# Whitening, window attention and a mixture of experts on one core: the attention scores of both halves of a chunk in one product, and the residual added up before the expert stage

## The chip, the cores and the metric

The program runs on one core of one Trainium2 chip. The metric is the device time of one execution in microseconds (us).

## What is computed

The input x has 16 images of 56 x 56 tokens with 64 channels, float32. Cut to what matters, the reference is:

```python
x = whiten(x)                     # per group of 16 channels: covariance over all tokens, 5 Newton steps
t = tokens(x)                     # (16, 3136, 64)
u = ln(t)                         # attention, window of 16 to each side, keys = values = queries = u
s = softmax(u @ window(u) / 8); a = ln(s @ window(u)) * gamma + beta
t = t + a
n = ln(t)                         # mixture of 8 experts, top 2
logits = n @ router_w.T; combine = renormalised top-2 of softmax(logits)
out = n + sum_e combine[e] * (gelu(n @ w1[e] + b1[e]) @ w2[e] + b2[e])
x = t + out
```

So the normalised tokens n enter the result twice: through the experts and, unchanged, as a part of `out`; t enters once more.

## The kernel before

The tokens are worked in G = 56 chunks. A chunk holds 448 tokens of each of two halves of the input (H = 2), seven blocks of 64 queries (NB = 7, BLK = 64), CH = 448. In the channel layout ("paired") the 128 partitions are 64 channels of the one half above 64 of the other, and 448 columns are tokens.

The program has three stages, written by hand for each engine as a fixed order with semaphores between them.

The first stage (to about 100 us) sums up the covariance and works out the whitening matrix.

The middle stage is a software pipeline: in step g each engine works on chunk g (whitening and the first normalisation), on g-1 (its transposition to the channel layout), g-2 (values, scores, exponential), g-3 (the product of probabilities and values, called pv below), g-4 (its normalisation and the residual t) and g-5, g-6 (transposition of n, store to the buffer tn_spill in DRAM, router logits). The `step` functions of the engines are this order; the first steps are unrolled, the rest is a loop over seven steps, which VectorE (DVE), ScalarE (ACT), TensorE (PE), GpSimd (POOL) and the queue of SP each turn by themselves. What matters around the change:

- ScalarE, in this order: centred input xt_s (L459), logits (L468), square of y (L474), copy of y (L477), the keys of chunk g-1 from PSUM to `keys_t` (L482), square of pv (L487), values (L493), copy and store of n (L505, L507), the exponential of the scores (L517), and the logarithm and power of the three normalisations of the step (L522, L524).
- VectorE: the sum of both squares (L737, waits for L487), statistics of t (L747 to L756, read from `resid`), one to three pieces of the routing, the end of the normalisations (L771 to L775, wait for ScalarE's power), x normalised (L780), seven products for t_s (L786, one a block), n (L794) and a small part of it (L796).
- TensorE: bias and whitening product of chunk g (L942, L944, L947, wait for xt_s), transposition of g-1 (L934, L927), pv (L1029, waits for t_s and the exponential), values (L1041), transposition of n, the mask (L1058) and the scores (L1063), the transposition of the next x and the router.
- The scores are two products a block, one a half: 64 partitions of keys by 64 queries, read from the same tile `keys_t`, in two banks by half.
- GpSimd: adds beta to yb (L418) and adds t_s and yb into `resid` (L426).

The last stage runs 56 chunks through the experts, four pairs of experts (j = 0 to 3) each: first layer (L1094), GELU on ScalarE (L546), the routing weights spread (L1104), VectorE's gate (L843), second layer into p2 (L1115, L1119). The sum of the experts for chunk g-1 is transposed back (L934) from the tile y3. VectorE writes y3 in `together` (L878): p2 plus the rows of n, which the SP queue has loaded once more from tn_spill into the room of t_s (`rows`, L319). `finish` (L883) adds `resid`, which holds t. High and low parts of n for the first layer come from a second load of tn_spill (L325, L559, L817).

## Time and profile before

| | us |
|---|---|
| median of 3 runs | 1190.85 |
| lowest, highest | 1187.67, 1198.36 |
| the profiled execution | 1198.36 |
| its span, first to last instruction | 1196.5 |
| TensorE busy in the span | 1115.0 |
| VectorE busy | 913.3 |
| ScalarE busy | 614.6 |
| GpSimd busy | 146.7 |

All durations of the rows come from the profiled execution. "Idle before" is the time an engine stood still ahead of an instruction, and the name behind the arrow is what ended it. TensorE's matmuls overlap, so the start of the next group tells more than a duration. A float32 product is shown as two records. TensorE's clock has two levels, 2.4 GHz (granted 1.0) and 1.2 GHz (0.5); over the span the mean granted is 0.942.

### The profile page before, as it was taken

How to read it: one execution, taken by the hardware profiler on the slowest of the kernel's cores; microseconds unless marked ns; L12 is line 12 of the kernel's file. 1: busy time of each engine (PE TensorE's matmuls, PEld its weight loads, DVE VectorE, ACT ScalarE, POOL GpSimd, SP SyncE). 2: the span in 40 equal slices, each digit the busy share in tenths (PEclk: the TensorE clock that was granted, in tenths of full speed). 3: DMA queues.
4: the chain of work that ended last, by engine and by line, in shares of the span. 5: the costliest groups of instructions: out<-in, count | busy, mean ns of one | idle time of the engine just before them, and what ended most of it. 6: DMA issues, size and time to landing. Idle time of an engine off the chain costs nothing.

```text
span 1196.5 us, 29077 instructions
## 1 busy us (share of the span) xinstructions
PE 1115.0 (93%) x9550; PEld 748.8 (63%) x9550; DVE 913.3 (76%) x2575; ACT 614.6 (51%) x975; POOL 146.7 (12%) x173
## 2 busy tenths in 40 slices
PE   7958999989899898989869999999999999999998
PEld 6836777777777777777655455555555555555553
DVE  6943678877777787878768877777787777777775
ACT  0015566656556565656435555555555555555553
POOL 6021222222222222222210000000000000000000
PEclk9957999999989898989759999999999999999999
DMA  9501121211211111211111222222222222222222
GB/s 291 195 22 27 48 60 50 61 48 46 61 44 51 47 54 47 54 47 35 37 54 39 69 69 68 68 68 69 69 69 69 69 68 68 68 69 69 69 69 47
DMA packets 136171, 78.69 MB, mean 66 GB/s; under 512 B 112416, under 2 KB 134176, under 8 KB 135344
## 3 DMA queue, kind: packets, MB, share of 16 engines
q1 hardware_dynamic: 127040, 64.78, 20.9%
q10 hardware_dynamic: 8064, 12.85, 2.9%
q0 software_dynamic: 1008, 0.43, 0.2%
q14 instruction: 41, 0.34, 0.1%
q8 instruction: 18, 0.29, 0.1%
HBM read 52.33 MB, written 25.69 MB: 65 GB/s over the span
## 4 chain that ended last, share of the span: by engine, by line
PE 64%; DVE 22%; ACT 5%; issue 5%; SPq 2%; DMA 1%; DVEq 0%; POOL 0%; ACTq 0%; POOLq 0%
PE p L1119 16%; PE p L1094 15%; PE p L1104 9%; DVE t_s L786 5%; PE p L1029 5%; PE p L1063 4%; PE p L934 3%; PE p L1041 3%; DVE sm L737 2%; PE p L927 2%; ACT prob L517 2%; DVE st L747 2%; PE p L1115 2%; DVE xn_s L780 2%; PE p L1058 2%
## 5 line engine op out<-in xcount | busy, mean ns | idle before, releaser
L546 ACT ACTIVATE arena<-p,b_s 128x896 f32<-128x896 f32 x224 | 225.4, 1007 | 245.9 <-PE p L1094 245.2
L843 DVE TENSOR_TENSOR arena<-arena,p 128x896 f32<-128x896 f32 x224 | 242.9, 1084 | 93.0 <-PE p L1104 89.8
L1119 PE MATMUL p<-arena,w_s 128*64 128x448 f32 x896 | 215.7, 560 | 0.3 <-DVE arena L843 0.3
L1094 PE MATMUL p<-thl,w_hi 128*128 128x448 f32 x448 | 165.0, 450 | 0.5 <-DVE thl L817 0.5
L1104 PE MATMUL p<-arena,selector 128*128 128x448 bf16 x448 | 124.7, 360 | 3.5 <-DVE arena L843 3.0
L1094 PE MATMUL p<-thl,w_lo 128*128 128x448 f32 x448 | 127.6, 366 | 0.0
L1104 PEld LDWEIGHTS p<-arena,selector 128*128 128x128 bf16 x448 | 25.5, 97 | 161.6 <-issue 116.1
L737 DVE TENSOR_REDUCE sm<-sq 128x14 f32<-128x896 f32 (+1 forms) x59 | 61.3, 1039 | 81.3 <-ACT sq L487 59.3
L1094 PEld LDWEIGHTS p<-thl,w_hi 128*128 128x128 f32 x448 | 85.8, 192 | 21.4 <-issue 1.0
L418 POOL TENSOR_TENSOR yb<-yb,bet 128x448 f32<-128x448 f32 x56 | 59.2, 1058 | 317.4 <-DVE xn_s L780 317.4
L1094 PEld LDWEIGHTS p<-thl,w_lo 128*128 128x128 f32 x448 | 84.9, 190 | 7.3
L1063 PEld LDWEIGHTS p<-arena 64*96 64x96 f32 x1568 | 72.8, 165 | 22.2 <-issue 22.2
L517 ACT ACTIVATE prob<-p 96x896 f32<-96x896 f32 x56 | 51.1, 913 | 62.4 <-PE p L1063 62.4
L1063 PE MATMUL p<-arena 64*96 64x64 f32 x1568 | 80.5, 252 | 0.0
L786 DVE SCALAR_TENSOR_TENSOR t_s<-p,sm,gam 128x64 f32<-128x64 f32 x392 | 80.0, 276 | 0.1
L474 ACT ACTIVATE sq<-p 128x455 f32<-128x455 f32 x56 | 30.8, 550 | 90.9 <-PE p L947 90.9
L1119 PEld LDWEIGHTS p<-arena,w_s 128*64 128x64 f32 x896 | 49.4, 135 | 44.4 <-issue 34.3
L1029 PE MATMUL p<-v_s,prob 96*64 96x65 f32 x1568 | 64.4, 239 | 12.3 <-DVE t_s L786 9.4
L426 POOL TENSOR_TENSOR resid<-t_s,yb 128x448 f32 (+1 forms) x56 | 59.4, 1060 | 98.7 <-DVE comb L796 98.3
L1029 PEld LDWEIGHTS p<-v_s,prob 96*64 96x64 f32 x1568 | 58.2, 152 | 17.4 <-issue 17.0
L493 ACT ACTIVATE v_s<-p 96x896 f32<-96x896 f32 x56 | 51.2, 915 | 27.1 <-PE p L1041 27.1
L817 DVE TENSOR_TENSOR thl<-arena,thl 64x896 fp32r<-64x896 f32 x56 | 60.8, 1085 | 1.7
(174 smaller groups left out, 1817.5 us busy)
## 6 DMA issues: line engine op xcount, KB each, us to landing
tn_spill<-tnt_s ACTq DMA_DIRECT2D x56, 224.0 KB, 2.0
arena<-tn_spill SPq DMA_DIRECT2D x56, 224.0 KB, 3.4
t_s<-tn_spill SPq DMA_DIRECT2D x56, 224.0 KB, 2.5
arena<-in_x_dram SPq DMA_DIRECT2D x112, 96.0 KB, 2.1
out_dram<-arena SPq DMA_DIRECT2D x112, 96.0 KB, 1.8
resid<-in_x_dram SPq DMA_DIRECT2D x6, 1568.0 KB, 13.2
resid<-in_x_dram SPq DMA_DIRECT2D x6, 384.0 KB, 7.1
arena<-in_x_dram SPq DMA_DIRECT2D x112, 16.0 KB, 2.0
```

The lines of the kernel that those rows point to most:

```text
L426: v.tensor_tensor(resid[:, bass.ds(q * CH, CH)].rearrange("p (b c) -> p b c", b=NB), t_s[:, sl], yb[:, cq, :, 0:C], ALU.add).then_inc(s_t2, 1)
L517: a.activation(prob[:, :, :], p34[0:KEYS, :, 0:CH], ACT.Exp, scale=SCALE).then_inc(s_p, 1)
L546: a.activation(hid[:, j % 2, :].rearrange("p (h n) -> p h n", h=H), (p34 if j % 2 == 0 else p56)[:, :, 0:CH], ACT.Gelu, bias=b1_s[:, j:j + ...
L737: v.tensor_reduce(sm[:, 0, of, :], sq[:, of, :, 0:C], AX.X, ALU.add).then_inc(s_red, 1)
L786: last = v.scalar_tensor_tensor(t_s[:, sl3, b, :], o_s[:, b, 0:C], sm[:, 9, 1, b:b + 1], gam1[:, :], ALU.mult, ALU.mult)
L817: v.tensor_tensor(thl[64:128, c], tn_in[:, c].rearrange("p (h n) -> p h n", h=H), thl[0:64, c].bitcast(f32), ALU.subtract).then_inc(s_lo, 1)
L843: v.tensor_tensor(gated[:, j % 2, :].rearrange("p (h n) -> p h n", h=H), hid[:, j % 2, :].rearrange("p (h n) -> p h n", h=H), p01[:, :, 0: ...
L1029: last = t.matmul(p7[64 * half:64 * half + 64, cell * (C + 1):(cell + 1) * (C + 1)], prob[:, h, b * BLK:(b + 1) * BLK], v_s[:, b, h, :], s ...
L1063: last = t.matmul(p34[0:KEYS, h, b * BLK:(b + 1) * BLK], keys_t[r, at_b:at_b + KEYS], keys_t[r, at_b + WIN:at_b + WIN + BLK], start=False, ...
L1094: last = t.matmul(bank[:, h, 0:CH], w[:, 128 * j:128 * (j + 1)], thl[:, c, h, :], start=(k == 0), stop=(k == 1))
L1104: last = t.matmul(p01[:, h, 0:CH], selector[:, (4 * h + j) * 128:(4 * h + j + 1) * 128], ct_s[:, c, :], start=True, stop=True)
L1119: last = t.matmul(p2[64 * h:64 * h + 64, 0:CH], w2_s[:, j, :], gated[:, j % 2, h * CH:(h + 1) * CH], start=False, stop=(j == 3))
```

## The change

Five things change.

1. Scores. `keys_t` gets one row of 480 columns for each of the seven places of a chunk, with its own 16 columns of the neighbours at each end. A new tile `qry` holds the queries of three chunks as seven blocks of 128 columns: the queries of the upper half in the first 64 columns on the upper 64 partitions, those of the lower half in the others on the lower, and zeros elsewhere. A block's scores are one product of 128 partitions: 96 keys by 128 query columns. The scores lie block by block in the two banks, and so do `prob` and the mask (512 and 384 columns).
2. ScalarE copies the two edges of 16 columns to the neighbours' rows, then the keys, then the queries of each half. TensorE's waits for the last of them have the new semaphore s_xnts. GpSimd clears `qry` before the middle stage.
3. ScalarE's exponential of the scores stands behind the logarithm and the power.
4. GpSimd adds yb onto t_s in place, and a step later t_s + tn_s into `resid`, which so holds t + n (semaphore s_res). VectorE reads t from t_s, not from `resid`.
5. In the last stage the load of the rows goes, with `together` on VectorE; ScalarE copies p2 to y3 behind its second GELU.

The instructions of ScalarE in one step of the middle stage, before (p is a PSUM bank, arena the room that holds keys_t and qry):

```order
L474 ACTIVATE sq<-p 128x455 [waits norm_var,y]
L477 ACTIVATE yb<-p 128x455 [waits tn,t2]
L482 ACTIVATE arena<-p 128x448 [waits scores,xn_t]
L487 ACTIVATE sq<-p 128x455 [waits norm_var,pv]
L493 ACTIVATE v_s<-p 96x14x64 [waits pv,v]
L505 ACTIVATE tnt_s<-p 128x448 [waits logits,tn_t]
L507 DMA tn_spill<-tnt_s 128x448 [waits tn_t_copied]
L517 ACTIVATE prob<-p 96x896 [waits scores]
L522 ACTIVATE sm<-sm 128x21 [waits norm_var]
```

And of the change:

```order
L470 ACTIVATE sq<-p 128x455 [waits norm_var,y]
L473 ACTIVATE yb<-p 128x455 [waits tn,t2]
L482 ACTIVATE arena<-p 128x16 [waits scores,xn_t]
L484 ACTIVATE arena<-p 128x16
L485 ACTIVATE arena<-p 128x448
L488 ACTIVATE arena<-p 64x7x64 x2
L494 ACTIVATE sq<-p 128x455 [waits norm_var,pv]
L500 ACTIVATE v_s<-p 96x14x64 [waits pv,v]
L512 ACTIVATE tnt_s<-p 128x448 [waits logits,tn_t]
L514 DMA tn_spill<-tnt_s 128x448 [waits tn_t_copied]
L524 ACTIVATE sm<-sm 128x21 [waits norm_var]
L531 ACTIVATE prob<-p 96x896 [waits scores]
```

Four copies more stand between the copy of y and the square of pv, and the exponential has moved behind the logarithm (L524) and the power (L526, not in the shown rows).

TensorE at the end of the same step, before (the values' transposition, that of n, mask and scores):

```order
L1041 MATMUL p<-eye,arena 96x128 [waits v_copied,keys_copied]
L1041 MATMUL p<-eye,arena 96x128 x6
L934 MATMUL p<-eye,tn_s 128x128 [waits xt_copied,tn]
L934 MATMUL p<-eye,tn_s 128x128 x2
L927 MATMUL p<-eye,tn_s 64x64 x2
L1058 MATMUL p<-outside,eye_h 96x448 [waits probs,keys_copied]
L1058 MATMUL p<-outside,eye_h 96x448
L1063 MATMUL p<-arena 96x64 x14
```

And of the change:

```order
L1038 MATMUL p<-eye,arena 96x128 [waits v_copied,keys_copied]
L1038 MATMUL p<-eye,arena 96x128 x6
L934 MATMUL p<-eye,tn_s 128x128 [waits xt_copied,tn]
L934 MATMUL p<-eye,tn_s 128x128 x2
L927 MATMUL p<-eye,tn_s 64x64 x2
L1055 MATMUL p<-outside,eye_h 96x512 [waits probs,keys_and_queries_copied]
L1058 MATMUL p<-arena 96x128 x4
L1055 MATMUL p<-outside,eye_h 96x384
L1058 MATMUL p<-arena 96x128 x3
```

Fourteen score products of 64 columns have become seven of 128, which wait for the queries' copy as well.

The diff, cut to its core:

```diff
@@ -156,7 +156,9 @@
         x2 = carve(at, [4, CH])
-        keys_t = carve(at, [WIN + CPI * CH + WIN])
+        keys_t = carve(at, [7, CH + 2 * WIN])
+        qry = carve(at, [3, NB, H * BLK])
@@ -181,7 +183,7 @@
         v_s = sb("v_s", [KEYS, NB, H, C + 1])
-        prob = sb("prob", [KEYS, H, CH])
+        prob = sb("prob", [KEYS, NB, H * BLK])
         sq = sb("sq", [128, 2, NB, C + 1])
@@ -214,16 +214,15 @@
         s_red, s_xn = sem("pv_squares_summed"), sem("xn")
-        s_xnt, s_kts = sem("xn_t"), sem("keys_copied")
+        s_xnt, s_kts, s_xnts = sem("xn_t"), sem("keys_copied"), sem("keys_and_queries_copied")
         s_vt, s_vs, s_s, s_p, s_o = sem("v"), sem("v_copied"), sem("scores"), sem("probs"), sem("pv")
...
         s_t2, s_tn, s_mr = sem("t2"), sem("tn"), sem("mean_scaled")
-        s_tnt, s_tnts, s_l, s_ls = sem("tn_t"), sem("tn_t_copied"), sem("logits"), sem("logits_copied")
+        s_res, s_tnt, s_tnts, s_l, s_ls = sem("resid"), sem("tn_t"), sem("tn_t_copied"), sem("logits"), sem("logits_copied")
         s_sp = [sem(f"spilled{i}") for i in range(3)]
...
         s_ti = [sem(f"tn_in{i}") for i in range(2)]
-        s_tr = [sem(f"tn_rows_in{i}") for i in range(2)]
         s_hi, s_lo, s_cs, s_cpt = sem("tn_hi"), sem("tn_lo"), sem("comb_steps"), sem("comb_parts")
@@ -314,18 +313,12 @@
-            def rows(g, c):
-                wait(sp, s_y3s, g - 1)
-                sp.dma_start(tn_rows[:, c, :], spill[g]).then_inc(s_tr[c], 16)
             def step3(g, c, has):
...
                                  spill[g].rearrange("(h p) n -> p h n", h=H)).then_inc(s_ti[c], 16)
-                    if not isinstance(g, int):
-                        rows(g, c)
                 if has(2):
@@ -338,9 +331,6 @@
             sp.wait_ge(s_s, G)
-            sp.wait_ge(s_t2, G)
-            for c in range(2):
-                rows(c, c)
             with sp.Fori(1, G // 2) as i:
@@ -407,8 +397,9 @@
             pool.wait_ge(s_prep, 1)
-            v.memset(keys_t[:, 0:WIN], 0.0)
-            v.memset(keys_t[:, WIN + CPI * CH:], 0.0).then_inc(s_zero, 1)
+            v.memset(qry, 0.0)
+            v.memset(keys_t[:, 0, 0:WIN], 0.0)
+            v.memset(keys_t[:, 6, WIN + CH:], 0.0).then_inc(s_zero, 1)
@@ -423,8 +414,13 @@
                         wait(pool, s_tn, q)
-                    v.tensor_tensor(resid[:, bass.ds(q * CH, CH)].rearrange("p (b c) -> p b c", b=NB), t_s[:, sl],
-                                    yb[:, cq, :, 0:C], ALU.add).then_inc(s_t2, 1)
+                    v.tensor_tensor(t_s[:, sl], t_s[:, sl], yb[:, cq, :, 0:C],
+                                    ALU.add).then_inc(s_t2, 1)
+                if has(4):
+                    q, sl = g - 4, SLOT2[prv(c, 4)]
+                    wait(pool, s_tn, q + 1)
+                    v.tensor_tensor(resid[:, bass.ds(q * CH, CH)], t_s[:, sl].rearrange("p b c -> p (b c)"),
+                                    tn_s[:, sl].rearrange("p b c -> p (b c)"), ALU.add).then_inc(s_res, 1)
@@ -433,7 +429,7 @@
-            walk(pool, step, 7, G, 4, after)
+            walk(pool, step, 7, G, 5, after)
@@ -479,7 +475,18 @@
                     wait(act, s_s, q - 1)
-                    a.activation(keys_t[:, WIN + cq * CH:WIN + (cq + 1) * CH], p2[:, 0:CH], ACT.Copy).then_inc(s_kts, 1)
+                    if isinstance(q, int) and q == 0:
+                        act.wait_ge(s_zero, 2)
+                    if cq < 6:
+                        a.activation(keys_t[:, cq + 1, 0:WIN], p2[:, CH - WIN:CH], ACT.Copy)
+                    if cq > 0:
+                        a.activation(keys_t[:, cq - 1, WIN + CH:], p2[:, 0:WIN], ACT.Copy)
+                    a.activation(keys_t[:, cq, WIN:WIN + CH], p2[:, 0:CH], ACT.Copy).then_inc(s_kts, 1)
+                    for h in range(H):
+                        r = slice(64 * h, 64 * h + 64)
+                        last = a.activation(qry[r, SLOT2[cq], :, 64 * h:64 * h + 64], p2[r, 0:CH].rearrange("p (b q) -> p b q", b=NB), ACT.Copy)
+                    last.then_inc(s_xnts, 1)
                 if has(3):
@@ -510,11 +517,6 @@
                     a.activation(top[:, 3, :], top[:, 2, :], ACT.Exp).then_inc(s_gexp, 1)
-                if has(2):
-                    q = g - 2
-                    wait(act, s_s, q + 1)
-                    a.activation(prob[:, :, :], p34[0:KEYS, :, 0:CH], ACT.Exp, scale=SCALE).then_inc(s_p, 1)
                 lo, hi = norms(has)
@@ -522,6 +524,12 @@
                     a.activation(sm[:, 7, lo:hi, :], sm[:, 6, lo:hi, :], ACT.Exp, scale=-0.5).then_inc(s_r, 1)
+                if has(2):
+                    q = g - 2
+                    wait(act, s_s, q + 1)
+                    a.activation(prob[:, :, :].rearrange("p b q -> p (b q)"),
+                                 p34[0:KEYS].rearrange("p a n -> p (a n)")[:, 0:NB * H * BLK], ACT.Exp, scale=SCALE).then_inc(s_p, 1)
@@ -562,6 +570,10 @@
                         gelu(g, c, j)
+                if has(1):
+                    wait(act, s_l2, 4 * g)
+                    wait(act, s_tt, g - 1)
+                    a.activation(y3, p2[:, 0:CH], ACT.Copy).then_inc(s_y3s, 1)
                 if has(0):
@@ -742,9 +754,8 @@
                     wait(dve, s_t2, g - 3)
-                    t4 = resid[:, bass.ds((g - 4) * CH, CH)].rearrange("p (b c) -> p b c", b=NB)
                     for b in range(NB):
-                        last = v.bn_stats(st[:, b, :], t4[:, b, :])
+                        last = v.bn_stats(st[:, b, :], t_s[:, sl4, b, :])
                     last.then_inc(s_v, 1)
@@ -781,7 +792,7 @@
                 if has(3):
-                    wait(dve, s_t2, g - 4)
+                    wait(dve, s_res, g - 4)
                     for b in range(NB):
@@ -789,9 +800,10 @@
                 if has(4):
+                    wait(dve, s_res, g - 5)
                     wait(dve, s_tnt, g - 5)
                     v.scalar_tensor_tensor(sm[:, 3, 2, :], sm[:, 0, 2, :], -0.5, sm[:, 9, 2, :], ALU.mult, ALU.mult).then_inc(s_mr, 1)
-                    v.tensor_tensor(tn_s[:, sl4], t4, sm[:, 9, 2, :].unsqueeze(2).to_broadcast([128, NB, C]), ALU.mult)
+                    v.tensor_tensor(tn_s[:, sl4], t_s[:, sl4], sm[:, 9, 2, :].unsqueeze(2).to_broadcast([128, NB, C]), ALU.mult)
                     wait(dve, s_mr, g - 3)
@@ -859,23 +871,11 @@
                             ct_copy(g + 1, 1 - c)
-                        if j == 1 and has(1):
-                            together(g - 1, 1 - c)
                         gate(g, c, j)
...
                 elif has(1):
-                    together(g - 1, 1 - c)
                     finish(g - 1, 1 - c)
-            def together(q, cq):
-                wait(dve, s_l2, 4 * q + 4)
-                wait(dve, s_tt, q)
-                if isinstance(q, int):
-                    wait(dve, s_tr[cq], 16 * (q // 2 + 1))
-                else:
-                    wait(dve, s_tr[cq], 16 * (cur["fin"] + 1))
-                v.tensor_tensor(y3, p2[:, 0:CH], tn_rows[:, cq, :], ALU.add).then_inc(s_y3s, 1)
@@ -1000,7 +1000,7 @@
                     wait(pe, s_tnts, q + 1)
-                    wait(pe, s_kts, min(g - 1, G) if isinstance(g, int) else g - 1)
+                    wait(pe, s_xnts, min(g - 1, G) if isinstance(g, int) else g - 1)
                     wait(pe, s_ls, q)
@@ -1015,7 +1015,7 @@
                     wait(pe, s_xn, q + 1)
-                    wait(pe, s_kts, q)
+                    wait(pe, s_xnts, q)
                     wait(pe, s_ls, g - 5)
@@ -1027,19 +1027,16 @@
                             last = t.matmul(p7[64 * half:64 * half + 64, cell * (C + 1):(cell + 1) * (C + 1)],
-                                            prob[:, h, b * BLK:(b + 1) * BLK], v_s[:, b, h, :], start=True, stop=True)
+                                            prob[:, b, 64 * h:64 * h + 64], v_s[:, b, h, :], start=True, stop=True)
                     last.then_inc(s_o, 1)
...
                     wait(pe, s_vs, q)
-                    if isinstance(q, int) and q == 0:
-                        pe.wait_ge(s_zero, 2)
                     for b in range(NB):
-                        at_b = cq * CH + b * BLK
                         last = t.transpose(p56[0:KEYS, b // 4, (b % 4) * 128:(b % 4 + 1) * 128],
-                                           keys_t[:, at_b:at_b + KEYS], eye[:, :])
+                                           keys_t[:, cq, b * BLK:b * BLK + KEYS], eye[:, :])
                     last.then_inc(s_vt, 1)
@@ -1052,16 +1049,15 @@
-                    wait(pe, s_kts, q + 2 if has(1) else q + 1)
+                    wait(pe, s_xnts, q + 2 if has(1) else q + 1)
                     wait(pe, s_p, q)
-                    for h in range(H):
-                        t.matmul(p34[0:KEYS, h, 0:CH], eye_h[0:KEYS, 0:KEYS], outside[:, 0:CH], start=True, stop=False)
-                    for b in range(NB):
-                        at_b = cq * CH + b * BLK
-                        for h in range(H):
-                            r = slice(64 * h, 64 * h + 64)
-                            last = t.matmul(p34[0:KEYS, h, b * BLK:(b + 1) * BLK], keys_t[r, at_b:at_b + KEYS],
-                                            keys_t[r, at_b + WIN:at_b + WIN + BLK], start=False, stop=b == NB - 1)
+                    for k, blocks in enumerate((range(4), range(4, NB))):
+                        t.matmul(p34[0:KEYS, k, 0:128 * len(blocks)], eye_h[0:KEYS, 0:KEYS], outside[:, 0:128 * len(blocks)],
+                                 start=True, stop=False)
+                        for b in blocks:
+                            last = t.matmul(p34[0:KEYS, k, (b % 4) * 128:(b % 4 + 1) * 128],
+                                            keys_t[:, cq, b * BLK:b * BLK + KEYS], qry[:, SLOT2[cq], b, :],
+                                            start=False, stop=b == blocks[-1])
                     last.then_inc(s_s, 1)
```

## Rows read from the trace of the kernel before

**Rows 1.** Busy time of each engine in three stretches: middle stage, drain, last stage
```profile
core 0: us, PE busy (x) PEld busy (x) DVE busy (x) ACT busy (x) POOL busy (x), PEclk, DMA share, GB/s
126.40:570.00 443.60, 414.07 (x5243) 334.85 (x5243) 348.52 (x1536) 260.69 (x545) 103.82 (x98) 0.95 0.18 51
570.00:632.00 62.00, 46.95 (x384) 36.12 (x385) 42.99 (x177) 22.51 (x45) 9.61 (x10) 0.61 0.13 42
632.00:1176.00 544.00, 541.48 (x3024) 286.38 (x3023) 436.25 (x718) 299.41 (x327) 0.00 (x0) 1.00 0.27 68
```

**Rows 2.** Line L942 between 126 and 571 us: durations in ns, first and last start
```profile
L942 PE MATMUL p<-bet_rows,ones_h x50: 353/367/562, 126.4 to 570.0; 128*128 128x455 bf16 x50
```

**Rows 3.** The same table for fifteen plain steps and for the one behind a turn
```profile
126.40:254.70 128.30, 122.23 (x1606) 99.16 (x1607) 101.18 (x458) 79.08 (x166) 31.80 (x30) 1.00 0.20 55
...
329.40:341.40 12.00, 11.77 (x108) 9.34 (x109) 8.09 (x36) 5.50 (x12) 2.08 (x2) 0.64 0.06 20
```

**Rows 4.** Timeline of a steady step, TensorE: start us, duration us, what, [idle before, releaser]
```profile
349.87 0.37 PE L942 MATMUL p<-bet_rows,ones_h 128*128 128x455 bf16 x1 [0.20 <-ACT xt_s L459]
...
353.06 0.97 PE L1041 MATMUL p<-eye,arena 128*96 128x128 f32 x7
...
355.06 1.41 PE L1063 MATMUL p<-arena 64*96 64x64 f32 x28
...
358.40 0.37 PE L942 MATMUL p<-bet_rows,ones_h 128*128 128x455 bf16 x1 [0.20 <-ACT xt_s L459]
```

**Rows 5.** The same step, ScalarE
```profile
351.66 0.54 ACT L477 ACTIVATE yb<-p 128x455 f32<-128x455 f32 x1
352.09 0.55 ACT L482 ACTIVATE arena<-p 128x448 f32<-128x448 f32 x1
353.17 0.55 ACT L487 ACTIVATE sq<-p 128x455 f32<-128x455 f32 x1 [0.52 <-PE p L1029]
...
356.51 0.91 ACT L517 ACTIVATE prob<-p 96x896 f32<-96x896 f32 x1 [0.23 <-PE p L1063]
357.33 0.21 ACT L522 ACTIVATE sm<-sm 128x21 f32<-128x21 f32 x1
...
357.71 0.63 ACT L459 ACTIVATE xt_s<-p,neg_mean 128x448 f32<-128x448 f32 x1
```

**Rows 6.** The same step, VectorE
```profile
353.82 1.09 DVE L737 TENSOR_REDUCE sm<-sq 128x14 f32<-128x896 f32 x1 [1.06 <-ACT sq L487]
...
356.68 0.17 DVE L756 SCALAR_TENSOR_TENSOR sm<-sm 128x7 f32<-128x7 f32 x1
...
357.82 0.18 DVE L771 TENSOR_TENSOR sm<-sm 128x21 f32<-128x21 f32 x1 [0.35 <-ACT sm L524]
```

**Rows 7.** Groups of ScalarE's instructions, 126 to 570 us: busy us, mean ns
```profile
L468 ACT ACTIVATE logits<-p 128x56 f32<-128x56 f32 x50 | 10.7, 215 | 0.0
```

**Rows 8.** Timeline of a step in which VectorE turns its loop
```profile
324.83 1.09 DVE L737 TENSOR_REDUCE sm<-sq 128x14 f32<-128x896 f32 x1 [2.66 <-issue]
...
328.13 0.17 DVE L756 SCALAR_TENSOR_TENSOR sm<-sm 128x7 f32<-128x7 f32 x1
328.33 0.22 ACT L522 ACTIVATE sm<-sm 128x21 f32<-128x21 f32 x1 [1.88 <-DVE sm L756]
...
329.42 0.56 PE L942 MATMUL p<-bet_rows,ones_h 128*128 128x455 bf16 x1 [2.20 <-ACT xt_s L459]
```

**Rows 9.** Timeline of the drain, the first of two such steps
```profile
589.96 0.17 DVE L771 TENSOR_TENSOR sm<-sm 128x14 f32<-128x14 f32 x1 [3.10 <-ACT sm L524]
...
592.17 1.79 PE L1029 MATMUL p<-v_s,prob 96*64 96x65 f32 x28 [1.84 <-DVE t_s L786]
```

**Rows 10.** Timeline of a chunk of the last stage
```profile
820.69 0.97 PE L1119 MATMUL p<-arena,w_s 128*64 128x448 f32 x4
...
821.90 0.96 ACT L559 ACTIVATE thl<-arena 64x896 fp32r<-64x896 f32 x1
...
822.79 0.49 PE L934 MATMUL p<-eye,arena 128*128 128x128 f32 x3
```

5 lines of the change are left out of this document (2 added, 3 removed).

## The prediction

> **What bounds the kernel now.** I read the windows by stage first. The middle stage (whitening, attention and routing, 56 chunks) runs from about 100 to 600 us, the last stage (the experts) from 632 us to the end. In the last stage TensorE is busy 541.48 of 544 us [rows 1]: it is the bound there, and work moved between the other engines counts only if it makes TensorE wait. In the middle stage it is busy 414.07 of 443.60 us, so something else closes the cycle.
>
> One line marks the step: the bias product L942, 50 times from 126.4 to 570.0 us [rows 2], so 49 steps in 443.6 us. Fifteen undisturbed ones take 128.30 us, 8.55 us each [rows 3]. If 39 steps cost that, 443.6 - 39 x 8.55 leaves 110.1 us for five pairs of 22.0 us: one step in which VectorE turns its loop, and one behind it in which TensorE's granted clock is lower (a mean of 0.64 over 329.4 to 341.4 us, against 1.00 [rows 3]).
>
> The timeline of a steady step shows the cycle. On TensorE it goes from L942 at 349.87 to the next at 358.40, 8.53 us, with a wait of only 0.20 us for the centred input xt_s [rows 4]. On ScalarE the reader is to see where the queue is free: the keys' copy L482 at 352.09 is followed by the square L487 only at 353.17, since that waits for attention's product. The next to look at is the end: the exponential L517 at 356.51, right when the scores come in, then the logarithm L522, the power, and xt_s at 357.71 [rows 5]. VectorE's reduction L737 starts 0.65 us after that square, its last variance step L756 comes 2.86 us later, and L771 waits for ScalarE [rows 6]. So two paths arrive within half a microsecond of each other: scores to exponential to xt_s, and square to VectorE to logarithm. Before the change the second has some slack: L756 ends at 356.85 and the logarithm is taken at 357.33.
>
> **The change, part by part: ScalarE's queue in the middle stage.** Ahead of the square of the attention product now stand two copies of 16 columns and two of 448 columns on 64 rows. Neither exists in this trace. For the wide ones the nearest row is the keys' copy: 0.55 us long, and copies in a row start 0.43 us apart (351.66 to 352.09) [rows 5]. For the narrow ones it is the copy of 56 columns, 0.215 us [rows 7]; less the 0.11 us by which neighbours overlap (0.54 - 0.43), 0.1 us each. From 352.09 on: 0.2 for the narrow ones, 3 x 0.43 for the keys and the two query halves, so the square can start at 353.58 instead of 353.17. Only 0.41 of 1.06 us shows; the rest lies in the wait for the product.
>
> The Trainium skill, ScalarE: Activation LUTs, section "What ACT_TABLE_LOAD costs", gives an activation with immediate scale 186 ns plus 0.833 ns per column, neighbours overlapping by some 93 ns. That would be 559 ns and 466 ns apart for 448 columns, against 550 and 430 in the trace, and by it the square would come 0.1 us later than I say.
>
> **The order of exponential and logarithm.** With the square at 353.58, the reduction starts at 354.23 and L756 at 357.09. In the turn step, where the logarithm waits for exactly this, it follows L756 by 0.20 us (328.13 to 328.33 [rows 8]): 357.29. Logarithm and power take 0.38 us (357.33 to 357.71 in rows 5), so the exponential of the scores, which now stands behind them, starts at 357.67 instead of 356.51. Exponential 0.82 us (356.51 to 357.33): xt_s at 358.49. From xt_s to L942 0.69 us (357.71 to 358.40): the next L942 at 359.18. The step is 359.18 - 349.87 = 9.31 us, and this closes on itself: nothing in it depends on the old arrival of the product. Against 8.55 us that is +0.76, times 39: **+29.6 us**.
>
> **The turn steps.** There the exponential had long been done when the logarithm came (L522 waited 1.88 us for L756 [rows 8]); behind the logarithm, its 0.82 us less almost nothing is added: 328.33 + 0.38 + 0.82 + 0.69 = 330.22 for L942 instead of 329.42, +0.80 x 5 = **+4.0 us**. In the slow-clock steps behind them TensorE takes 12.00 us for what it does in 8.5 [rows 3]: the extra copies lie beside its slower products, the logarithm comes before the scores, and what the order gains (0.38) the longer scores take. I count 0, with 0.5 either way.
>
> **The scores.** 28 records on 64 rows become 14 on 128 rows. The old ones take 1.41 us; seven records with the same 96-column weights and 128 moving columns (L1041) take 0.97 [rows 4], so 14 take up to 1.94, +0.53 us: done at 357.0. The exponential cannot start before 357.67 anyway; the wait for the logarithm hides it. Were that cover gone, it would cost 0.5 x 56 = 28 us. The mask product keeps its 896 columns. TensorE also waits for the query halves before the scores, which are copied by 353.7, while the scores come at 355.
>
> The Trainium skill, TensorEngine Tiling (Array Packing), section "Theoretical Speedup", speaks against this part: with a contraction of 64 rows, two row tiles side by side give up to twice the speed, and this is given up. Doubled, the scores would take 2.82 us and end at 357.9, 0.2 us past the cover, 39 x 0.25 = 10 us more than my sum; the trace's records say less.
>
> **The start.** In the six steps before 126.4 us the same is added at a lower clock, where more of it is hidden: between 0 and 6 x 0.76 = 4.6, I take the middle, **+2.3 us**. The clearing of 2688 columns on GpSimd falls where that engine idles.
>
> **The drain of the pipeline (570 to 632 us).** Here the new order helps: VectorE's L771 waited 3.10 us for the power behind the exponential, and after it TensorE's attention product waited 1.84 us for t_s [rows 9]. With the logarithm first both go; next late is the exponential itself. Two such steps, 2 x 1.84 less 2 x 0.35 for longer scores: **-3.0 us** (bounds 0 and -3.7).
>
> **GpSimd.** Two additions per chunk become three, 1.06 us each (103.82 us for 98 [rows 1]): 3.2 of 9.3 us. The second has to be there for the statistics at about 355.5; it starts right after tn as before. The third comes behind it, and its readers (the slot of t_s, one step later) have 4 us. Cost 0. If VectorE had to wait for it, up to 1.06 us per step.
>
> **The last stage.** The reload of the rows and VectorE's addition go, and ScalarE gets a copy of 448 columns between its second and third GELU. TensorE's second layer starts at 820.69 and lasts 0.97, and its transposes, which need the copy, come at 822.79; ScalarE's own neighbour there, L559, starts at 821.90 [rows 10]. A copy at 821.75 ends at 822.30: 0.5 us of slack. L559 starts 0.4 us later, the third GELU hardly at all. Gain 0, since TensorE does not wait there; if the slack were wrong, up to 0.55 x 56 = 31 us lost.
>
> **Sum.** 29.6 + 4.0 + 0 + 2.3 - 3.0 = +32.9 us. The profiled execution took 1198.36 us for a span of 1196.5; it would take 1231. It is the slowest of the three runs, so on their median of 1190.85 us I forecast **1224 us**. For the ends: if copies do not overlap and a narrow one costs 0.215, the queue is 0.6 us longer (0.23 + 3 x 0.12), the step 9.9 and the total 1247. If the copies hide wholly, L756 ends at 356.85, the logarithm comes at 356.88, L942 at 358.77: 8.90 us, +0.35 x 39 + 3.3 = 17, so 1208.
>
> **Rivals.**
> The queue hides the copies (copies on half the rows cheaper than any row shows): 1208 us, worked out above. For it: the queue has 0.65 us free. Against it: 64 rows never came cheaper than 128 here.
> The score matmuls cost what row tiling promises: 1234 us.
> The turn's stall goes. VectorE stood still for 2.66 us with no releaser [rows 8], as it jumps back; its body shrinks from 308 rows of the order to 224. If the shorter body is no longer fetched anew, five pairs lose what they take above two plain steps, 22.0 + 0.8 - 2 x 9.31 = 4.2 us each: 1203 us. Against it: three quarters of the body are still there.
> The clock falls more often. TensorE waits 0.2 us per step now and some 0.5 us then (9.31 less 8.33 of the step's work and up to 0.53 for the scores); in the turn it waited 2.20 us [rows 8] and the clock fell. In every second step it would cost (12.0 - 9.31) x 20 = 54 us: 1278 us. Against it: the waits stay far under that one.
> The other side, not slower: the last stage pays it back. If VectorE's gate, not TensorE's own pace, sets the 10 us step, the 0.54 us it is freed of comes off 56 times: 30 us, 1194 us. It decides from 33/56 = 0.59 us per chunk on. For it: TensorE's records are modelled at their ends, so that a slower supply could hide in them. Against it: 541.48 busy of 544 [rows 1].
>
> **Chances.** Forecast 0.68, copies hidden 0.10, row tiling 0.03, turn gone 0.07, clock 0.04, last stage 0.08. Within 1% (1179 to 1203 us, about what a measurement of this kernel can tell from no change) lie most of the last stage's case and half of the turn's, and a little of the hidden copies: 0.10. Faster needs the last stage and another: 0.04. Slower: 0.86. The range of 1204 to 1246 us takes in the hidden copies and nearly all of the queue's bounds and leaves out clock, last stage and part of the turn.
>
> **What would show it.** Right: L942 every 9.3 us; the square right behind the last query copy, with no wait; the logarithm waiting for L756's successor, then the exponential with no wait for the scores; TensorE waiting about 0.5 us for xt_s; the last stage at the same 544 us. Wrong: the exponential still released by the scores, a step under 9.0 or over 9.7 us, a VectorE wait on GpSimd, a waiting TensorE in the last stage, or a low clock outside the turns.

## The result and the profile after

The changed kernel takes 1251.18 us (median of 4 runs, 1249.44 to 1251.91) against 1189.40 us for the kernel before in the same comparison: a ratio of 1.049 (95% interval 1.044 to 1.054). It is slower, as forecast, but by 62 us where I had said 33; 1251 lies above my range.

The page of the changed kernel: span, busy time, and the clock granted to TensorE in 40 slices.

```profile
span 1250.5 us, 27348 instructions
...
PE 1140.2 (91%) x8766; PEld 793.1 (63%) x8766; DVE 888.6 (71%) x2519; ACT 687.7 (55%) x1239; POOL 209.9 (17%) x230
...
PEclk9958888997888889888885999999999999999999
```

The windows by stage, as in [rows 1], then a plain step and the one behind it:

```profile
127.10:628.20 501.10, 443.56 (x4558) 379.08 (x4559) 347.14 (x1537) 308.68 (x728) 157.01 (x148) 0.88 0.16 45
...
686.00:1230.00 544.00, 542.04 (x3028) 287.25 (x3027) 412.50 (x665) 317.05 (x381) 0.00 (x0) 1.00 0.18 45
...
187.71:197.17 9.46, 8.05 (x93) 6.90 (x94) 6.37 (x31) 6.16 (x16) 3.20 (x3) 1.00 0.18 51
197.17:207.56 10.39, 9.46 (x94) 8.08 (x95) 6.60 (x31) 6.31 (x16) 3.22 (x3) 0.84 0.15 44
```

The last stage is unchanged: in 544 us TensorE is busy 542.04, before 541.48. All of the loss lies in the middle stage: its 49 steps take 501.1 us (127.1 to 628.2, from L942 to L942) against 443.6. The first of them starts 0.7 us later than before, and from the last to the end of the span it is 622.3 us against 626.5, so that 57.5 + 0.7 - 4.2 = 54.0 us is the difference of the spans. The mean clock of the stage fell from 0.95 to 0.88. The last two rows show what happens: a step at full clock takes 9.46 us, the one behind it 10.39 us at 0.84. In that second step the granted clock is at its lower level, 0.50, from about 198.2 to 200.2 us, right behind a wait of 1.30 us for xt_s, and at 1.00 again from 201.2 us on. Only 19 of the 49 steps keep the plain pace. The other 30 take 10.7 us on average; ten of them belong to the five pairs at a turn of VectorE's loop, and 20 do not.

The plain step, TensorE. Against [rows 4] the reader is to see the wait at the end, 1.30 us where it was 0.20, and that the scores take hardly longer: from the first mask product to what follows the scores it is 1.95 us (192.18 to 194.13), and pv starts 1.87 us behind L942.

```profile
187.71 0.37 PE L942 MATMUL p<-bet_rows,ones_h 128*128 128x455 bf16 x1 [1.21 <-ACT xt_s L455]
...
189.58 0.99 PE L1029 MATMUL p<-v_s,prob 96*64 96x65 f32 x28
...
192.18 0.42 PE L1055 MATMUL p<-outside,eye_h 96*96 96x512 bf16 x1
192.43 1.04 PE L1058 MATMUL p<-arena 128*96 128x128 f32 x8
...
194.13 0.49 PE L934 MATMUL p<-eye,arena 128*128 128x128 f32 x3
...
197.17 0.37 PE L942 MATMUL p<-bet_rows,ones_h 128*128 128x455 bf16 x1 [1.30 <-ACT xt_s L455]
```

The rows of the kernel before for the same two distances, in the step of [rows 4]: mask and scores take 1.85 us (354.55 to 356.40), and pv starts 2.22 us behind L942 (352.09).

```profile
352.09 1.04 PE L1029 MATMUL p<-v_s,prob 96*64 96x65 f32 x28 [0.18 <-DVE t_s L786]
...
354.55 0.58 PE L1058 MATMUL p<-outside,eye_h 96*96 96x448 bf16 x2
...
356.40 0.55 PE L934 MATMUL p<-eye,arena 128*128 128x128 f32 x3
```

ScalarE in the same step, to be read against [rows 5]: the queue runs without a gap from 189.05 through two narrow copies, the keys (L485), the queries (L488) and the square of pv (L494), which starts 3.89 us behind L942. After the values and the copy of n ScalarE stands still for 1.94 us until VectorE's L767, and the exponential (L531) comes behind logarithm and power with no wait for the scores.

```profile
189.50 0.55 ACT L473 ACTIVATE yb<-p 128x455 f32<-128x455 f32 x1
189.93 0.19 ACT L482 ACTIVATE arena<-p 128x16 f32<-128x16 f32 x1
189.99 0.20 ACT L484 ACTIVATE arena<-p 128x16 f32<-128x16 f32 x1
190.06 0.58 ACT L485 ACTIVATE arena<-p 128x448 f32<-128x448 f32 x1
190.48 1.10 ACT L488 ACTIVATE arena<-p 64x448 f32<-64x448 f32 x2
191.60 0.55 ACT L494 ACTIVATE sq<-p 128x455 f32<-128x455 f32 x1
...
195.32 0.22 ACT L524 ACTIVATE sm<-sm 128x21 f32<-128x21 f32 x1 [1.94 <-DVE sm L767]
...
195.70 0.90 ACT L531 ACTIVATE prob<-p 96x896 f32<-96x896 f32 x1
196.50 0.62 ACT L455 ACTIVATE xt_s<-p,neg_mean 128x448 f32<-128x448 f32 x1
```

VectorE, against [rows 6]: it starts its sum 0.66 us behind that square and ends its variance step L767 at 195.29, just before the logarithm:

```profile
192.26 1.09 DVE L749 TENSOR_REDUCE sm<-sq 128x14 f32<-128x896 f32 x1 [2.58 <-ACT sq L494]
...
195.12 0.17 DVE L767 SCALAR_TENSOR_TENSOR sm<-sm 128x7 f32<-128x7 f32 x1
```

So the step is one ring: L942, whitening, square and copy of y, the copies, square of pv, VectorE, logarithm, power, exponential, xt_s, L942.

In the drain the two waits of [rows 9] are gone or short: L782 (L771 before) no longer waits for ScalarE, and that product of pv waits 0.50 us where it waited 1.84. The product behind it has kept its wait, 2.84 us where it was 2.56. TensorE's rows:

```profile
639.55 1.78 PE L1029 MATMUL p<-v_s,prob 96*64 96x65 f32 x28
...
647.77 1.04 PE L1029 MATMUL p<-v_s,prob 96*64 96x65 f32 x28 [0.50 <-DVE t_s L797]
```

### The profile page after: what moved, and what is told of

Same layout as the page of the kernel before. It is cut to its first block, busy times and chain, and to the rows that moved or that the text cites. A ratio compares the mean times of both kernels' runs of the same rounds, so it can differ in the third digit from the quotient of the medians.

```text
span 1250.5 us, 27348 instructions
## 1 busy us (share of the span) xinstructions
PE 1140.2 (91%) x8766; PEld 793.1 (63%) x8766; DVE 888.6 (71%) x2519; ACT 687.7 (55%) x1239; POOL 209.9 (17%) x230
## 4 chain that ended last, share of the span: by engine, by line
PE 60%; DVE 19%; ACT 12%; issue 8%; DMA 1%; DVEq 0%; ACTq 0%; SPq 0%; POOL 0%; POOLq 0%
PE p L1115 15%; PE p L1090 14%; PE p L1100 9%; PE p L944 5%; DVE sm L749 4%; PE p L934 4%; DVE st L758 4%; DVE arena L629 3%; PE p L927 3%; ACT xt_s L455 2%; ACT arena L488 2%; ACT sq L494 2%; PE p L942 2%; PE p L1111 2%; PE p L947 2%
## 5 line engine op out<-in xcount | busy, mean ns | idle before, releaser
L749 DVE TENSOR_REDUCE sm<-sq 128x14 f32<-128x896 f32 (+1 forms) x59 | 61.3, 1039 | 161.3 <-ACT sq L494 148.0
L1058 PE MATMUL p<-arena 128*96 128x128 f32 x784 | 106.4, 276 | 0.0
L1058 PEld LDWEIGHTS p<-arena 128*96 128x96 f32 x784 | 100.7, 167 | 3.5
L942 PE MATMUL p<-bet_rows,ones_h 128*128 128x455 bf16 x56 | 23.4, 417 | 65.2 <-ACT xt_s L455 63.7
L417 POOL TENSOR_TENSOR t_s<-t_s,yb 128x448 f32<-128x448 f32 x56 | 59.1, 1056 | 86.5 <-DVE comb L808 86.0
L1029 PE MATMUL p<-v_s,prob 96*64 96x65 f32 x1568 | 68.6, 250 | 3.5 <-DVE t_s L797 3.3
L1029 PEld LDWEIGHTS p<-v_s,prob 96*64 96x64 f32 x1568 | 64.3, 167 | 3.8 <-issue 3.2
L524 ACT ACTIVATE sm<-sm 128x21 f32<-128x21 f32 (+2 forms) x60 | 13.1, 219 | 96.7 <-DVE sm L767 95.1
L1038 PE MATMUL p<-eye,arena 128*96 128x128 f32 x392 | 61.2, 302 | 3.0 <-ACT arena L485 0.8
```

What stands on the lines that cost most here:

```text
L749: v.tensor_reduce(sm[:, 0, of, :], sq[:, of, :, 0:C], AX.X, ALU.add).then_inc(s_red, 1)
L1029: last = t.matmul(p7[64 * half:64 * half + 64, cell * (C + 1):(cell + 1) * (C + 1)], prob[:, b, 64 * h:64 * h + 64], v_s[:, b, h, :], star ...
L1038: last = t.transpose(p56[0:KEYS, b // 4, (b % 4) * 128:(b % 4 + 1) * 128], keys_t[:, cq, b * BLK:b * BLK + KEYS], eye[:, :])
L1058: last = t.matmul(p34[0:KEYS, k, (b % 4) * 128:(b % 4 + 1) * 128], keys_t[:, cq, b * BLK:b * BLK + KEYS], qry[:, SLOT2[cq], b, :], start=F ...
```

## The experiments

My theory after the result: the whole loss is this ring, plus the clock, which falls behind TensorE's longer wait. Rivals: the parts cost singly (order, copies, residual), or the scores do. In the table the ratio is to the kernel before on the same chip; "step" is the plain step from L942 to L942 in us (two numbers where two kinds alternate), and the clock is the mean granted between 127 and 570 us.

| kernel | median us | ratio (95%) | step | clock |
|---|---|---|---|---|
| before | 1187.6 to 1192.2 | 1 | 8.50 | 0.95 |
| changed | 1251.18 | 1.049 (1.044 to 1.054) | 9.47 | 0.88 |
| 1 exponential first again | 1208.43 | 1.016 (1.007 to 1.024) | 8.68, 9.15 | 0.96 |
| 2 before, new order only | 1192.01 | 1.001 (0.997 to 1.005) | 8.47 | 0.95 |
| 3 changed, idle products | 1223.78 | 1.029 (1.021 to 1.037) | 9.46 | 0.97 |
| 4 before, residual part only | 1192.13 | 1.003 (0.999 to 1.007) | 8.50, 8.89 | 0.96 |
| 5 changed, queries later | 1188.85 | 0.999 (0.996 to 1.002) | 8.47, 8.9 | 0.97 |
| 6 changed, copies on 128 rows | 1228.65 | 1.032 (1.024 to 1.041) | 9.25 | 0.90 |
| 7 before, products in the turn | 1179.14 | 0.994 (0.990 to 0.998) | 8.50 | 1.00 |
| 8 as 7, new order | 1189.83 | 1.001 (0.998 to 1.005) | 8.47 | 0.98 |
| 9 as 5, products in the turn | 1183.84 | 0.996 (0.993 to 0.999) | 8.47, 8.9 | 0.99 |
| 10 before, copies ahead of keys | 1209.63 | 1.015 (1.006 to 1.023) | 9.00 to 9.05 | 0.98 |
| 11 as 10, new order | 1214.08 | 1.021 (1.012 to 1.029) | 9.11 | 0.97 |
| 12 before, copies behind keys | 1196.18 | 1.008 (1.005 to 1.010) | 8.50, 8.82 | 0.97 |
| 13 as 12, new order | 1249.01 | 1.052 (1.046 to 1.057) | 9.11 | 0.84 |

### 1. The old order in the changed kernel

```diff
+                if has(2):
+                    q = g - 2
+                    wait(act, s_s, q + 1)
+                    a.activation(prob[:, :, :].rearrange("p b q -> p (b q)"),
+                                 p34[0:KEYS].rearrange("p a n -> p (a n)")[:, 0:NB * H * BLK], ACT.Exp, scale=SCALE).then_inc(s_p, 1)
                 lo, hi = norms(has)
```

The same lines are gone from behind the power.

> The changed kernel with one part undone: ScalarE's exponential of the scores stands ahead of the logarithm and the power again. Theory (ScalarE's queue and this order set the step): the square stays at 3.9 us behind L942, L767 ends at 7.6, the logarithm comes at about 7.6 instead of the exponential, xt_s at 8.0, the next L942 at 8.7 us instead of 9.47. TensorE then waits some 0.5 us a step instead of 1.28, and its clock falls only behind the turns of VectorE's loop. 49 steps give 38 us, the clock another 10 to 15, the drain loses 3: about 1203 us. Rival (the new score products or the longer queue set the step, the order costs nothing): steps stay at 9.4, 1245 to 1255 us.

1208 us: 43 of the 62 us are gone, 5 less than I gave, as many steps take 9.15 us and not 8.7. ScalarE's queue is as long as in the changed kernel, the square just as late; but the exponential now fills the time in which ScalarE waited for VectorE, as its rows show:

```profile
152.91 1.10 ACT L488 ACTIVATE arena<-p 64x448 f32<-64x448 f32 x2
154.04 0.55 ACT L494 ACTIVATE sq<-p 128x455 f32<-128x455 f32 x1
...
156.96 0.91 ACT L524 ACTIVATE prob<-p 96x896 f32<-96x896 f32 x1 [1.14 <-PE p L1058]
157.78 0.21 ACT L530 ACTIVATE sm<-sm 128x21 f32<-128x21 f32 x1
```

### 2. The new order alone, in the kernel before

The mirror image of that edit, applied to the kernel before.

> The kernel before with one part of the change alone: the exponential of the scores behind the logarithm and the power. Theory: square at 3.3 us, logarithm at 7.0, exponential at 7.4, xt_s at 8.2, L942 every 8.9 us instead of 8.55: 17 us in 49 steps, 4 us in the turns, less 3 or 4 in the drain: 1205 to 1210 us, and more only if the clock falls in more places at a wait of 0.6 us. Rival (the order is neutral or a gain by itself, since VectorE gets its power earlier): 1180 to 1190 us.

My theory fell here: the order alone costs nothing that could be measured. The trace has the reason. With logarithm and power first, VectorE's t_s comes earlier, pv starts 1.88 us behind L942 instead of 2.22, the square at 2.91 instead of 3.30, and the ring closes at 8.47 us:

```profile
372.93 0.37 PE L942 MATMUL p<-bet_rows,ones_h 128*128 128x455 bf16 x1 [0.86 <-ACT xt_s L459]
...
374.81 0.99 PE L1029 MATMUL p<-v_s,prob 96*64 96x65 f32 x28
...
375.84 0.55 ACT L487 ACTIVATE sq<-p 128x455 f32<-128x455 f32 x1
...
381.40 0.37 PE L942 MATMUL p<-bet_rows,ones_h 128*128 128x455 bf16 x1 [0.50 <-ACT xt_s L459]
```

Read from there the changed kernel is plain: its square comes at 3.89 to 3.90, 0.99 later, and 8.47 + 0.99 = 9.46. I then held that order and queue cost only together.

### 3. TensorE kept busy

```diff
+                    if has(6):
+                        for k in range(12):
+                            t.matmul(p56[:, 1, 384:512], eye_h[:, :], ones_h[:, :], start=True, stop=True)
```

> The changed kernel, and on TensorE ahead of L942 in each step 12 small bf16 products (128 x 128 by 128 columns) into PSUM columns that nobody reads; they do no work of the computation. Theory (the clock falls because TensorE waits 1.28 us a step for xt_s): with the wait filled the granted clock stays at 1.00 outside the turns, steps stay at 9.47, and the 25 or so steps of 10.4 to 11 us go: 1222 to 1232 us. Rival (the clock falls because of the kind of products, full-height float32 ones with short streams, or by chance): the mean granted clock of the middle stage stays at 0.88 and the time at 1250 or above.

Twelve products that nobody reads, in every step ahead of L942, and the kernel is 27 us faster. The step is still 9.46 us, as the starts below show; TensorE stands still for only 0.52 us ahead of L942, the mean clock is 0.97, and the falls of the clock that are left lie at the turns. The five pairs of steps there take 109 us, as in the changed kernel; the other 39 steps take 369 us, where they take 392 in the changed kernel. TensorE's rows, L1013 being the added products:

```profile
383.78 0.84 PE L1013 MATMUL p<-ones_h,eye_h 128*128 128x128 bf16 x12
385.15 0.37 PE L942 MATMUL p<-bet_rows,ones_h 128*128 128x455 bf16 x1 [0.52 <-ACT xt_s L455]
...
394.61 0.37 PE L942 MATMUL p<-bet_rows,ones_h 128*128 128x455 bf16 x1 [0.52 <-ACT xt_s L455]
```

### 4. The residual and the last stage alone

The kernel before with resid = t_s + tn_s on GpSimd, without the reload of rows and with ScalarE's copy in place of `together`.

> The kernel before with the residual part of the change alone: GpSimd adds t and n into the residual buffer (three additions a step), the second load of the rows and VectorE's addition in the last stage go, ScalarE copies p2 to y3. Scores, queries and order as before. Theory: GpSimd's third addition and ScalarE's copy lie beside other work and TensorE bounds the last stage: step 8.55 us, last stage 544 us between the same marks, total within 5 us of the kernel before. Rival 1 (the last stage pays back what VectorE is freed of): up to 30 us faster. Rival 2 (GpSimd's additions delay the statistics or slow VectorE by their traffic): up to 1 us a step, 1200 to 1245 us.

No difference. In this kernel these parts are worth nothing either way.

### 5. The query copies behind the square of pv

```diff
                                  ACT.Square).then_inc(s_sq, 1)
+                if has(1):
+                    q, cq = g - 1, prv(c, 1)
+                    for h in range(H):
+                        r = slice(64 * h, 64 * h + 64)
+                        last = a.activation(qry[r, SLOT2[cq], :, 64 * h:64 * h + 64], p2[r, 0:CH].rearrange("p (b q) -> p b q", b=NB), ACT.Copy)
+                    last.then_inc(s_xnts, 1)
```

The same copies are gone from behind the keys' copy.

> The changed kernel, with the two query copies moved behind the square of pv on ScalarE; the new order of logarithm and exponential stays. Theory (with the logarithm first, every us that stands ahead of the square of pv in ScalarE's queue shows 1:1 in the step): the square starts 1.13 us earlier, at about 2.8 to 3.0 behind L942, where the product itself may hold it, and the step falls from 9.47 to 8.5 to 8.7 us, limited now by something else (the scores wait for the query copies, which are done near 4.6); 49 x 0.8 = 39 us off, the clock falls less often (a mean of 0.94 or more), in all 1190 to 1210 us. Rival (it is ScalarE's total work, or the exponential behind the logarithm, that makes the step): the copies only change places, 1240 to 1255 us.

1188.85 us: the whole loss is gone, with the new order, all copies and the 128-row scores still in place. In a step of the shorter kind the square starts at 2.91, TensorE waits 0.29 us, and the next L942 (L944 in this kernel) comes after 8.47 us. TensorE's row of such a step:

```profile
382.75 0.37 PE L944 MATMUL p<-bet_rows,ones_h 128*128 128x455 bf16 x1 [0.29 <-ACT xt_s L455]
```

ScalarE in the step behind it, keys, square, queries:

```profile
385.04 0.57 ACT L485 ACTIVATE arena<-p 128x448 f32<-128x448 f32 x1
385.66 0.55 ACT L490 ACTIVATE sq<-p 128x455 f32<-128x455 f32 x1
386.11 1.08 ACT L496 ACTIVATE arena<-p 64x448 f32<-64x448 f32 x2
```

### 6. The query copies on 128 rows

```diff
-                        last = a.activation(qry[r, SLOT2[cq], :, 64 * h:64 * h + 64], p2[r, 0:CH].rearrange("p (b q) -> p b q", b=NB), ACT.Copy)
+                        last = a.activation(qry[:, SLOT2[cq], :, 64 * h:64 * h + 64], p2[:, 0:CH].rearrange("p (b q) -> p b q", b=NB), ACT.Copy)
```

> The changed kernel, with both query copies on all 128 partitions instead of 64 each, so that the halves of qry that should be zero hold the other half's queries and the scores are sums over both halves: the result is another one, the work on every other engine is the same. Theory (a copy on 64 rows does not overlap the next activation and starts 0.56 us behind the last, one on 128 rows 0.43): the square of pv comes 0.25 us earlier, at 3.65, the step falls to 9.2 us, 10 to 14 us off and a little more by the clock: 1232 to 1242 us. Rival (the distance comes from the blockwise output with its gaps, not from the rows): copies still 0.56 us apart, step 9.47, 1248 to 1254 us.

The halves of `qry` that should be zero hold the other half's queries here, so this kernel does not compute the attention; the work of the other engines is the same. Twice the rows, and less time: keys, two query copies and the square now start 0.42 us apart, where on 64 rows it was 0.56 from the first query copy to the second and from there to the square. The square comes at 3.62, the step is 9.25 us. ScalarE's rows:

```profile
382.10 0.58 ACT L485 ACTIVATE arena<-p 128x448 f32<-128x448 f32 x1
382.52 1.03 ACT L488 ACTIVATE arena<-p 128x448 f32<-128x448 f32 x2
383.37 0.62 ACT L494 ACTIVATE sq<-p 128x455 f32<-128x455 f32 x1
```

The total fell by 22 us, more than the 10 to 14 I expected: 49 x 0.21 = 10 us by the pace, the rest came with fewer falls of the clock.

### 7 to 9. The clock in the turns

Twenty-four idle products ahead of L942, only in the step in which VectorE jumps back, in the kernel before:

```diff
+                    if has(6) and not isinstance(g, int) and c == 1:
+                        for k in range(24):
+                            t.matmul(p56[:, 1, 384:512], eye_h[:, :], ones_h[:, :], start=True, stop=True)
```

> The kernel before, with 24 products of 128 columns in a free part of p56 on TensorE ahead of L942 in the step in which VectorE jumps back (1 of 7), whose results nobody reads. Theory (of the 110 us that the five turn pairs take, the second step of each is slow only because the clock fell in TensorE's wait of 2.2 us): the clock stays at 1.0 behind the turn, the step behind it falls from about 12 to 9 us, 5 x 3 = 15 us off less what the products add, 1175 to 1185 us. Rival (the second step is slow by itself, as VectorE still runs behind, or the clock falls in the stall ahead of the products): 1187 to 1195 us.

It holds: 8.5 us less than the kernel before. VectorE's stall is still there, so the turn step still takes 10.30 us; the step behind it takes 9.00 instead of 12.00 ([rows 3]), as the clock stays at 1.00, and the five pairs together take 96 us instead of 110. The windows of the two steps:

```profile
319.40:329.70 10.30, 9.39 (x132) 7.82 (x133) 7.05 (x30) 5.33 (x12) 2.11 (x2) 1.00 0.23 61
329.70:338.70 9.00, 8.17 (x108) 6.63 (x109) 8.01 (x35) 5.26 (x12) 2.09 (x2) 1.00 0.07 27
```

The same with the new order:

> The kernel before, with the exponential behind logarithm and power and the same 24 products in the turn step. Theory: the order alone gave 8.47 us a step instead of 8.55 but more falls of the clock (TensorE waits longer for xt_s), so with the turn step's clock kept up it gains 39 x 0.08 = 3 us more than the kernel with the products alone: 1172 to 1182 us. Rival (the clock falls in other steps, which the products do not reach): the same as the order alone, 1187 to 1195 us.

The theory missed: no gain. The plain step is 8.47 us, but the clock now falls in steps that the products don't reach (0.98). And in kernel 5:

> The changed kernel, with the query copies behind the square of pv, and 24 products that nobody reads ahead of L942 in the step in which VectorE jumps back. Theory (both gains are there at once, since the one is in the plain steps and the other in the turns): 1188.85 less about 8 to 12 us, 1176 to 1183 us, under the kernel before (about 1188). Rival (with the new order the clock falls in other steps, as in the kernel before with order and products): 1185 to 1191 us.

1183.84 us, 5 us under kernel 5, about 1 above what I gave. That is a smaller gain than in the old order, and the intervals of the two ratios, 5 and 9, overlap.

### 10 to 13. Queue and order, each alone and together

Two copies of 448 columns on 128 rows into scratch in the kernel before, first ahead of the keys' copy:

```diff
+                    wait(act, s_kts, q)
+                    for k in range(2):
+                        a.activation(scr[:, k, :], p2[:, 0:CH], ACT.Copy)
                     a.activation(keys_t[:, WIN + cq * CH:WIN + (cq + 1) * CH], p2[:, 0:CH], ACT.Copy).then_inc(s_kts, 1)
```

> The kernel before, with two copies of 448 columns on 128 partitions into a place that nobody reads, ahead of the keys' copy on ScalarE; the exponential stays ahead of logarithm and power. Theory (a longer queue ahead of the square of pv costs only together with the new order): the square comes at 3.5 behind L942 instead of 3.3, the logarithm still follows the exponential, which the scores release, and the step stays at 8.55 to 8.65 us: 1187 to 1198 us. Rival (the longer queue costs by itself, in either order): the step is 8.55 + 0.2 to 0.9 us, over 1200 us, and this kernel and the next one differ by less than 8 us.

> The same two copies, with the exponential behind logarithm and power. Theory: the step is a ring through the square of pv; this starts at 3.51 behind L942 instead of 2.91, so that the step goes from 8.47 to 9.07 us, 49 x 0.6 = 29 us, and TensorE waits 0.8 to 0.9 us a step for xt_s, at which the clock falls now and then: 1212 to 1235 us. Rival (order and queue have nothing to do with each other): within 8 us of the kernel with the copies alone.

The first of the two went against me: 1210 us, a step of 9.00 to 9.05, even in the old order; and the new order added only 4 us to it, within the 8 of the rival. I had overlooked who else is behind those copies: TensorE's values wait for the keys, as TensorE's row of the first kernel shows:

```profile
152.98 0.97 PE L1045 MATMUL p<-eye,arena 128*96 128x128 f32 x7 [0.44 <-ACT arena L486]
```

That is a second ring, keys, values, scores, exponential, xt_s. So I put the copies behind the keys, where the changed kernel has its queries:

> The kernel before, with two copies of 448 columns on 128 partitions into a place that nobody reads, now between the keys' copy and the square of pv, where the changed kernel has its query copies (ahead of the keys they also held up the values on TensorE, which wait for the keys: it waited 0.44 us there). The exponential stays ahead. Theory (in the old order the queue ahead of the square has some 0.5 us of slack): the square starts at 3.51 behind L942 instead of 3.30, the step stays at 8.5 to 8.6 us, 1184 to 1194 us. Rival (copies cost by themselves wherever they stand): steps of 8.8 or more, over 1198 us.

> The same with the exponential behind logarithm and power. Theory (a ring through the square, in which each us ahead of it shows): the square at 3.51 instead of 2.91, the step 8.47 + 0.60 = 9.07 us, TensorE waits 0.9 us a step for xt_s; 49 x 0.55 = 27 us over the kernel with the same copies in the old order, 1210 to 1225 us. Rival (the order is neutral whatever the queue): both kernels within 8 us of each other.

Now order and queue part. Old order: 1196 us (2 above what I gave), with steps of 8.50 and 8.82 in turn, so the queue alone costs something. New order, same copies: 1249 us, as slow as the changed kernel. So the loss is there without any part of the change but its order: order alone 0, such a queue alone 7 to 9, both together 60 us. The pace came as computed (9.11 for 9.07), the total did not, since the clock fell to a mean of 0.84. Kernels 11 and 13 have the same plain step and differ by 35 us; their 49 steps take 463 and 499 us. The rows of TensorE show one difference. In 11 it stands still twice a step:

```profile
165.91 0.97 PE L1045 MATMUL p<-eye,arena 128*96 128x128 f32 x7 [0.84 <-ACT arena L486]
171.32 0.37 PE L946 MATMUL p<-bet_rows,ones_h 128*128 128x455 bf16 x1 [0.27 <-ACT xt_s L460]
```

In 13 once:

```profile
179.13 0.37 PE L948 MATMUL p<-bet_rows,ones_h 128*128 128x455 bf16 x1 [0.58 <-ACT xt_s L461]
...
188.24 0.37 PE L948 MATMUL p<-bet_rows,ones_h 128*128 128x455 bf16 x1 [1.14 <-ACT xt_s L461]
```

The windows from 127 to 570 us of kernel 11, clock 0.97:

```profile
127.00:570.00 443.00, 385.67 (x5022) 313.64 (x5018) 331.16 (x1463) 282.59 (x616) 98.37 (x93) 0.97 0.18 49
```

And of kernel 13, clock 0.84:

```profile
127.00:570.00 443.00, 405.58 (x4663) 331.68 (x4664) 307.61 (x1361) 264.24 (x574) 92.27 (x88) 0.84 0.16 46
```

Note the trap in them: kernel 13 shows TensorE busier than 11, because at half clock its products take longer. That the split of the wait is the reason for the clock is not shown: no kernel changed the split alone.

## Why the forecast was right in direction and wrong in size

The forecast had the middle stage at 29.6 + 4.0 = 33.6 us more; it is 57.5. Of the missing 24 us the pace is 6 and the clock outside the turns 23, while the turns took 5 less than said.

- **The plain step** (said 9.31 us, is 9.47). The ring was as written: logarithm behind L756's successor, exponential with no wait for the scores, the ring closed on itself. Mis-sized was the queue ahead of the square of pv. I took two query copies at the 0.43 us of 128-row copies; on 64 rows they are 0.56 apart, twice 0.13 more. The narrow ones were cheaper, 0.065 apart instead of 0.1. The square came at 3.89 instead of 3.71, and 0.16 a step, 39 times, is 6 us. The Trainium skill, ScalarE: Activation LUTs, section "What ACT_TABLE_LOAD costs", lets neighbours overlap by some 93 ns; on 128 rows the trace shows an overlap too, of 0.12 to 0.13 us (0.55 long, 0.42 to 0.43 apart), on 64 rows none shows (median duration 0.54, 0.56 apart).
- **The clock** (rival, chance 0.04, 54 us). This is the term that failed: the forecast counted 0 for it outside the turns. Leave out the five pairs of steps at the turns: the other 39 steps take 392.0 us, at the plain pace they would take 39 x 9.47 = 369.3, and the 22.7 us between them are steps in which the clock fell. Kernel 3 checks that: with the wait filled, the same 39 steps take 368.6 us. My argument against it was that TensorE would wait only 0.5 us. I had taken 0.53 us for longer scores (it was 0.1: 1.95 against 1.85 us, L1055 and L1058 together against L1058 and L1063 of before) and kept a wait that the new order removes, with pv at 1.87 instead of 2.22. Shorter work in a ring of fixed length is more waiting: 1.30 us. The clock fell in every second of these steps, 20 of 39, as the rival had it. The rival's price was too high, as those 20 take 10.6 us and not 12.0: a part of what the products lose lies in that wait.
- **The turns** (said +4.0, is -0.7). This term missed too. VectorE still stands still there with no releaser (2.96 us ahead of L749 at 283.04, 2.59 at 500.45). But the turn step takes 10.94 us on average against 10.35, +0.6 and not +0.8, and the step behind it 10.88 against 11.60, where I counted 0: the five pairs take 109.1 us against 109.8. The rival in which the shorter body ends the stall did not come true.
- **Start, drain, last stage** (said +2.3, -3.0, 0). Measured +0.7, and -4.2 for everything behind the last L942, the last stage unchanged. The "last stage pays back" rival is out: kernel 4 and the windows show TensorE at its own pace there.
- **The scores by row tiling** (rival, 0.03). The Trainium skill, TensorEngine Tiling (Array Packing), section "Theoretical Speedup", promises up to twice the speed for two row tiles of 64. Here giving them up cost 0.1 us on 1.85: the fourteen products on 64 rows had been hardly cheaper than the seven on 128. The forecast's own price of this rival was 8 us and not 10, as 357.88 is 0.21 past 357.67.
- **The scale.** The profiled execution of before (1198.36) was a high one. Its spans give +54, the medians +62; by scaling to the median I took 7 us off a total that the changed kernel, with runs within 2.5 us, did not have to give.

Not settled: why the clock falls more easily in the new order at nearly the same pace (kernel 8); what in a wait decides it, as kernel 13 with waits of 1.14 us has a lower mean (0.84) than the changed kernel with 1.30 (0.88); and what VectorE waits for in the turn, where the trace names no releaser and nothing here was tried on it.

## What to carry to other kernels

Moving an operation behind a wait and lengthening the queue ahead of the same wait can cost nothing and under 1% alone, and 5% together; price them in one ring, from an engine's instruction back to itself, and try the pair. Put work that nobody waits for behind the instruction that others wait for: moving two copies past one square gave back all of the 62 us. And when a change makes TensorE wait longer in one piece, price its clock too: a few products that nobody reads in that wait were worth 27 us here, and 0.6% in the kernel before.

## What the runs showed of the hardware

- An activation of 448 columns on 64 partitions does not let the next one start early: 0.56 us from start to start against 0.42 us on 128 partitions. Two copies of all rows held up the next activation 0.27 us less than two of half the rows.
- Copies of 16 columns last 0.18 to 0.20 us and are 0.06 to 0.07 us apart, far under what I took from one of 56 columns.
- At equal plain steps of 9.11 us and nearly equal standing time, TensorE's mean clock was 0.97 where that was split into 0.84 and 0.27 us, and 0.84 where it was one wait of 1.14 us; two kernels show this, and no run changed the split alone.
